# One block for the cross stage and the self-attention, with the attention's work cut in another way

**Profile.** How to read it: one execution, slowest core, us unless ns; L and a number is a source line. 1 busy time by engine, 2 the same in 40 slices (tenths; PEclk the granted TensorE clock), 3 DMA queues, 4 the chain that set the end, 5 groups by cost and what they waited for, 6 DMA issues and landing times. The chain is left out here.

```text
span 1460.5 us, 20492 instructions
## 1 busy us (share of the span) xinstructions
PE 1353.9 (93%) x6242; PEld 1079.0 (74%) x6242; DVE 1028.4 (70%) x1382; ACT 734.8 (50%) x1248; POOL 632.7 (43%) x495
## 2 busy tenths in 40 slices
PE   4998979999999999999999999999999999987257
PEld 3776768888888888788888888888888887864233
DVE  6746895867576857786768676767776764686877
ACT  2735554554455444544654465445544552553544
POOL 2514753564355434643564346334733551243410
PEclk9999989999999999999999999999999999998558
DMA  5592324452444242423542353335333535674000
GB/s 201 162 336 89 95 66 130 137 163 58 134 141 149 75 127 94 155 73 121 159 134 82 118 164 117 102 102 180 99 108 102 179 105 202 238 215 123 1 1 29
DMA packets 117499, 184.95 MB, mean 127 GB/s; under 512 B 11416, under 2 KB 48792, under 8 KB 117424
## 3 DMA queue, kind: packets, MB, share of 16 engines
q1 hardware_dynamic: 107072, 159.75, 33.8%
q0 software_dynamic: 7040, 19.40, 5.4%
q10 hardware_dynamic: 3312, 4.98, 0.9%
HBM read 150.02 MB, written 36.70 MB: 128 GB/s over the span
## 5 line engine op out<-in xcount | busy, mean ns | idle before, releaser
L91 PE MATMUL psum<-aq_hi,ct_hi 128*128 128x512 f32 (+1 forms) x832 | 327.7, 394 | 17.2 <-DVE ct_lo L554 16.8
L92 PE MATMUL psum<-aq_lo,ct_hi 128*128 128x512 f32 (+1 forms) x832 | 325.8, 392 | 0.0
L93 PE MATMUL psum<-aq_hi,ct_lo 128*128 128x512 f32 (+1 forms) x832 | 325.8, 392 | 0.0
L634 POOL TENSOR_TENSOR acc<-scores,acc 128x512 f32<-128x512 f32 (+1 forms) x176 | 270.0, 1534 | 90.5 <-ACT scores L522 80.8
L91 PE MATMUL psum<-p_hi,nat_hi 128*128 128x512 f32 x768 | 304.2, 396 | 3.5 <-DVE ostage L619 3.5
L93 PE MATMUL psum<-p_hi,nat_lo 128*128 128x512 f32 x768 | 300.2, 391 | 0.0
L92 PE MATMUL psum<-p_lo,nat_hi 128*128 128x512 f32 x768 | 299.6, 390 | 0.0
L569 DVE TENSOR_TENSOR mx<-scores,mx 128x512 f32<-128x512 f32 (+1 forms) x176 | 144.2, 819 | 178.1 <-ACT scores L517 177.9
L517 ACT ACTIVATE scores<-psum 128x512 f32<-128x512 f32 (+1 forms) x208 | 124.2, 597 | 269.3 <-PE psum L93 268.5
L554 DVE TENSOR_TENSOR ct_lo<-rawt,ct_hi 128x512 fp32r<-128x512 f32 (+1 forms) x205 | 204.7, 999 | 42.1 <-ACT ct_hi L509 42.0
L589 DVE TENSOR_TENSOR p_lo<-scores,p_hi 128x512 fp32r<-128x512 f32 x192 | 183.5, 961 | 49.4 <-ACT p_hi L530 26.9
(11 more groups left out here) (203 smaller groups left out, 1491.3 us busy)
## 6 DMA issues: line engine op xcount, KB each, us to landing
rawt<-in_ctx_t SPq DMA_DIRECT2D x193, 256.0 KB, 3.1
nat_raw<-in_ctx SPq DMA_DIRECT2D x96, 256.0 KB, 3.4
ctx_sums<-ostage POOLq DMA_DIRECT2D x16, 1024.0 KB, 7.6
aq_raw<-in_L_ffn_w SPq DMA_DIRECT2D x64, 256.0 KB, 3.0
sums_raw<-ctx_sums SPq DMA_DIRECT2D x32, 512.0 KB, 9.3
absorbed_q<-stage SPq DMA_DIRECT2D x32, 448.0 KB, 6.8
aq_raw<-absorbed_q SPq DMA_DIRECT2D x56, 256.0 KB, 3.5
rawt<-in_ctx_t ACTq DMA_DIRECT2D x15, 256.0 KB, 4.8
```

The source lines that it names most:

```text
L91: mm(out, wh, xh, start=first, stop=False)
L92: mm(out, wh, xl, start=False, stop=False)
L93: return mm(out, wl, xh, start=False, stop=last)
L634: pool.tensor_tensor(acc[0:r, :], scores[0:r, half, k, :], before, ALU.add).then_inc(s_sum, 1)
```

**Timings so far.**

| | us |
|---|---|
| median of 3 executions (1457.89 to 1461.35) | 1460.29 |
| the profiled execution's own time | 1462.11 |
| its span in the profile | 1460.5 |
| TensorE busy | 1353.9 (93%) |
| VectorE (DVE) busy | 1028.4 (70%) |
| ScalarE (ACT) busy | 734.8 (50%) |
| GpSimd (POOL) busy | 632.7 (43%) |

**Computes.**

```python
# x (8, 64, 512), ctx (8, 1601, 512)
xn = LN(LN(x)) * gamma + beta                      # cross attention, 16 heads of 64
q, (k, v) = xn @ w_q, split(ctx @ w_kv)
x = x + tanh(gate) * (softmax(q * 64**-0.5 @ k.T) @ v @ w_out + b_out)

xb = bf16(LN(x))                                   # self-attention, 16 heads of 32, bf16 products
q, k, v = (bf16(xb @ W + b) for W, b in ((Wq, bq), (Wk, bk), (Wv, bv)))
q, k = rope(q), rope(k)                            # pairs (even, odd) turned by cos, sin of the position
att = softmax(where(causal, bf16(q @ k.T) * 32**-0.5, -inf))
x = x + bf16(bf16(bf16(att) @ v) @ Wo + bo)

h = gelu((Q(LN(x)) @ Q(w1).T + b1) * scales)       # 512 -> 2048
x = x + (Q(h) @ Q(w2).T + b2) * scales             # 2048 -> 512
```

**Patch.** The self-attention's block is gone: `self_attention` now returns one function for each engine, and these run behind the cross stage's own in the same block. The product with `w_out` goes one row tile after the other (`wo_tile`), and norm, transposes and q/k/v products of earlier tiles are put between its tiles; the bias of `w_out` is added to x ahead of the last unit's output. The causal mask is put into the score banks by a matmul with the identity, and the scale of the scores moves into the exponential. Scores are computed in 64 x 64 blocks, one batch each (32 matmuls of a tile, and 4 for the mask, in place of 16), kept in this form, and transposed two heads at a time (8 transposes for 16); the product with v takes 32 matmuls for 16, and needs v with its two halves of the partitions swapped, which ScalarE copies. Bias and rotation of q and k are one set of instructions on VectorE, and the division is VectorE's too; GpSimd only makes the mask. ScalarE calls Sqrt, Exp and Gelu once on a dummy element where their tables are to be loaded. In the cross attention, unit 1's first three loads are issued together at k = 9, and `v_nat_tail` moves to k = 8. Memory places of the tiles change with it. The core of the diff:

```diff
         before = prologue(nc, A, sem, mem, M, banks, dram)
-        attention(nc, A, sem, mem, M, banks, dram, before)
-        self_attention(nc, A, sem, mem, M, banks, psum, dram)
+        attention(nc, A, sem, mem, M, banks, psum, dram, before)
         ffn(nc, A, sem, mem, M, banks, dram)
...
-        if half == 0:
-            v_nat_tail(dve, b)
...
+            if half == 0 and k == 8:
+                v_nat_tail(dve, b)
...
             if k + 5 < KT:
                 load_rawt(act, 0, 0, k + 5)
-            elif 9 <= k < 12:
-                load_rawt(act, 0, 1, (k - 8) % 3)
+            elif k == 9:
+                for i in (1, 2, 0):
...
+    def x_bias(dve):
         dve.wait_ge(s_x, 16 * RT + 16)
...
-        dve.wait_ge(s_yb, RT)
-        dve.wait_ge(s_st, 16 * UNITS)
-        link = M["chain"].on(dve)
-        for t in range(RT):
-            dve.wait_ge(s_y, t + 1)
-            link(dve.scalar_tensor_tensor(out=x1[:, t, :], in0=banks[4 + t], scalar=gate[:, 1:2], in1=xr[:, t, :],
-                                          op0=ALU.mult, op1=ALU.add))
-            link(dve.bn_stats(M["stats"][:, t, :], x1[:, t, :]))
+
+    def x_out(dve, link, t):
+        dve.wait_ge(s_y, t + 1)
+        if t == 0:
+            dve.wait_ge(s_yb, RT)
+            dve.wait_ge(s_st, 16 * UNITS)
+        link(dve.scalar_tensor_tensor(out=x1[:, t, :], in0=banks[4 + t], scalar=gate[:, 1:2], in1=xr[:, t, :],
+                                      op0=ALU.mult, op1=ALU.add))
+        link(dve.bn_stats(M["stats"][:, t, :], x1[:, t, :]))
 
     def cross_pe(pe):
...
-        def product(j, t):
-            rows = slice(t * P, (t + 1) * P)
-            return split3(pe.matmul, banks[4 + t][:, :], at_hi[:, j, rows], at_lo[:, j, rows],
-                          wo_hi[:, j, :], wo_lo[:, j, :], j == 0, j == J - 1)
-
+
+    def wo_tile(pe, t):
+        rows = slice(t * P, (t + 1) * P)
         for j in range(J):
-            pe.wait_ge(s_wo_lo, j + 1)
-            pe.wait_ge(s_at_lo, 2 * (j + 1))
-            if j < J - 2:
-                for t in range(RT):
-                    product(j, t)
-        for t in range(RT):
-            for j in (J - 2, J - 1):
-                ins = product(j, t)
-            ins.then_inc(s_y, 1)
+            if t == 0:
+                pe.wait_ge(s_wo_lo, j + 1)
+                pe.wait_ge(s_at_lo, 2 * (j + 1))
+            ins = split3(pe.matmul, banks[4 + t][:, :], at_hi[:, j, rows], at_lo[:, j, rows],
+                         wo_hi[:, j, :], wo_lo[:, j, :], j == 0, j == J - 1)
+        ins.then_inc(s_y, 1)
+
+    sa_sp, sa_act, sa_dve, sa_pool, sa_pe = self_attention(A, sem, mem, M, banks, psum, x_out, wo_tile, s_y, s_wo_lo, s_used)
 
     with nc.Block() as block:
...
             for n in range(EARLY_PIECES):
                 piece_low(dve, n)
+            x_bias(dve)
             for c in range(C):
                 v_out(dve, UNITS - 1, c)
             cross_dve(dve)
+            sa_dve(dve)
 
...
-    def rotate(eng, i, t):
-        pairs = qkv[:, t, i, :].rearrange("p (h f two) -> p h f two", f=F, two=2)
-        turned = rot[:, t, i, :].rearrange("p (h f two) -> p h f two", f=F, two=2)
-        even, odd = pairs[:, :, :, 0], pairs[:, :, :, 1]
-        cos, sin = (rope[:, a, :].unsqueeze(1).to_broadcast([P, SNH, F]) for a in range(2))
-        if t == 0:
-            eng.wait_ge(s_r, 16)
-        else:
-            eng.wait_ge(s_rot[i], 2 * t)
-        for n, (a, b) in enumerate(((even, cos), (odd, sin), (even, sin), (odd, cos))):
-            eng.tensor_tensor(products[:, i, n, :, :], a, b, ALU.mult).then_inc(s_prod[i], 1)
-        eng.wait_ge(s_prod[i], 4 * t + 4)
-        eng.tensor_tensor(turned[:, :, :, 0], products[:, i, 0, :, :], products[:, i, 1, :, :], ALU.subtract).then_inc(s_rot[i], 1)
-        eng.tensor_tensor(turned[:, :, :, 1], products[:, i, 2, :, :], products[:, i, 3, :, :], ALU.add).then_inc(s_rot[i], 1)
-
-    def normalise(eng, t, e):
-        if t >= 2:
-            eng.wait_ge(s_pt, 2 * (t - 1))
-        elif t == 0:
-            eng.wait_ge(s_pz, 1)
-        r = slice(SQ * e, SQ * (e + 1))
-        eng.tensor_tensor(pb[r, t % 2, :, SQ * e:SQ * (e + 1)], att[r, t % 2, :, :],
-                          small[r, t % 2, 2, :].unsqueeze(2).to_broadcast([SQ, SNH, SQ]), ALU.mult).then_inc(s_p[e], 1)
-
...
-            def shift(t):
-                s = t % 2
-                dve.wait_ge(s_sc, 2 * (t + 1))
-                if t >= 2:
-                    dve.wait_ge(s_p[1], t - 1)
-                    dve.wait_ge(s_p[0], t - 1)
-                link(dve.scalar_tensor_tensor(out=att[:, s, :, :], in0=sc[:, s, :, :], scalar=float(SDH ** -0.5),
-                                              in1=mask[:, :].unsqueeze(1).to_broadcast([P, SNH, SQ]),
-                                              op0=ALU.mult, op1=ALU.add))
-                link(dve.tensor_reduce(small[:, s, 0, :], att[:, s, :, :], AX.X, ALU.max))
-                dve.tensor_tensor(att[:, s, :, :], att[:, s, :, :], small[:, s, 0, :].unsqueeze(2).to_broadcast([P, SNH, SQ]),
-                                  ALU.subtract).then_inc(s_sub, 1)
-
-            def divide(t):
-                s = t % 2
-                dve.wait_ge(s_exp, t + 1)
-                link(dve.tensor_reduce(small[:, s, 1, :], att[:, s, :, :], AX.X, ALU.add))
-                dve.reciprocal(small[:, s, 2, :], small[:, s, 1, :]).then_inc(s_inv, 1)
-                dve.wait_ge(s_inv, t + 1)
-                normalise(dve, t, 0)
-
-            def ffn_norm(tiles):
...
-            def scores(t):
-                pe.wait_ge(s_rtc, t + 1)
-                if t:
-                    pe.wait_ge(s_sc, 2 * t)
-                else:
...
-            def p_transposes(t):
-                for e in range(2):
-                    pe.wait_ge(s_p[e], t + 1)
-                if t:
-                    pe.wait_ge(s_ptc, 2 * t)
-                for hd in range(SNH):
-                    ins = pe.transpose(banks[4 + hd // 8][:, (hd % 8) * SQ:(hd % 8 + 1) * SQ].bitcast(BF16), pb[:, t % 2, hd, :], ident[:, :])
-                    if hd % 8 == 7:
-                        ins.then_inc(s_pt, 1)
-
-            def p_v(t):
-                if t:
-                    pe.wait_ge(s_yc, t)
-                pe.wait_ge(s_v, t + 1)
-                for hd in range(SNH):
-                    pe.wait_ge(s_ptc, 2 * t + hd // 8 + 1)
-                    ins = pe.matmul(banks[6][:, hd * SDH:(hd + 1) * SDH], pt[:, t % 2, hd, :], qkv[:, t, 2, hd * SDH:(hd + 1) * SDH],
-                                    start=True, stop=True)
-                ins.then_inc(s_y, 1)
-
...
+    def sa_pool(pool):
+        pool.wait_ge(s_used, J * C)
+        pool.memset(causal[:, :], 0.0).then_inc(s_mask, 1)
+        for e in range(2):
+            pool.wait_ge(s_mask, 1 + e)
+            r = slice(SQ * e, SQ * (e + 1))
+            pool.affine_select(out=causal[r, :], in_=causal[r, :], compare_op=ALU.is_ge, fill=MASKED, base=0,
+                               pattern=[[-1, SQ]], channel_multiplier=1).then_inc(s_mask, 1)
+        pool.wait_ge(s_mask, 3)
+        pool.tensor_copy(mask[:, :, :], causal[:, :].unsqueeze(1).to_broadcast([P, 4, SQ])).then_inc(s_mask, 1)
+
+    def sa_dve(dve):
+        link = M["chain"].on(dve)
+
+        def normed(t):
+            x_out(dve, link, t)
+            norm_from_stats(dve, link, M, slice(t, t + 1))
+            dve.tensor_scalar(h[:, t, :], x1[:, t, :], M["mv"][:, t, 0:1], M["std"][:, 1, t:t + 1],
+                              ALU.subtract, ALU.mult).then_inc(s_h, 1)
+
+        def bias_and_rotate(t):
+            dve.wait_ge(s_flat, 3 * (t + 1))
+            if t == 0:
+                dve.wait_ge(M["s_sw"], 128)
+                dve.wait_ge(s_r, 16)
+            else:
+                dve.wait_ge(s_rot, 2 * t)
+            dve.tensor_tensor(qkv[:, t, :, :], flat[:, t % 2, :, :], bias[:, 0:3, :], ALU.add).then_inc(s_biased, 1)
+            dve.wait_ge(s_biased, t + 1)
+            pairs = qkv[:, t, 0:2, :].rearrange("p i (h f two) -> p (i h) f two", f=F, two=2)
+            turned = rot[:, t, :, :].rearrange("p i (h f two) -> p (i h) f two", f=F, two=2)
+            even, odd = pairs[:, :, :, 0], pairs[:, :, :, 1]
+            cos, sin = (rope[:, a, :].unsqueeze(1).to_broadcast([P, 2 * SNH, F]) for a in range(2))
+            for n, (a, b) in enumerate(((even, cos), (odd, sin), (even, sin), (odd, cos))):
+                dve.tensor_tensor(products[:, n, :, :], a, b, ALU.mult).then_inc(s_prod, 1)
+            dve.wait_ge(s_prod, 4 * (t + 1))
+            dve.tensor_tensor(turned[:, :, :, 0], products[:, 0, :, :], products[:, 1, :, :], ALU.subtract).then_inc(s_rot, 1)
+            dve.tensor_tensor(turned[:, :, :, 1], products[:, 2, :, :], products[:, 3, :, :], ALU.add).then_inc(s_rot, 1)
+
...
+        def shift(t):
+            s = t % 2
+            dve.wait_ge(s_sc, t + 1)
+            if t >= 2:
+                dve.wait_ge(s_p, t - 1)
```

(243 more changed lines are left out.)

300 lines of the change are left out of this document (115 added, 185 removed).

**Predicted.** TensorE was taken to bound the kernel up to the cross stage's last product, VectorE with the chain between engines behind it; 15 us (self-attention stage), 1 (Gelu table) and 3 (unit 1's loads) made 1460.3 - 19 = 1441 us, range 1434 to 1449.

**Effect.** The kernel needs nearly the same time, 0.42% less.

The changed kernel takes 1453.3 us (median of 9 executions, 1450.48 to 1455.9) where the kernel before takes 1461.35 us in the same runs: a ratio of 0.9958, 95% interval 0.9947 to 0.997. Two of the nine executions of the kernel before took 2782.14 and 3739.1 us; the ratio leaves them out, and the median of the other seven is 1460.29 us. So the change gains 7.0 us by the medians and 6 us by the ratio (4 to 8 by its interval), where 19 were forecast, and 1453.3 us lies outside the stated range.

What follows compares the result with a forecast made beforehand.

Steps and rivals of the forecast that it cites:

- another gain: Start of unit 1: loads issued sooner give 3 us, all on the path, since VectorE behind works without pause.
- The self-attention's 15 us: Stage from first tile of x to last maximum, 94 us before: three things together shorten it by 15 us.
- not 13: Self-attention: tile-by-tile order and bias with rotation on VectorE alone end the last rotation near 1351 us instead of 1364.
- not 2 to 3: Softmax and output: dropping the mask's instruction and the wait for GpSimd's division gives little more than 2 to 3 us.
- the forecast's chain through ScalarE: Softmax stretch: the chain from transposes to output through ScalarE sets the pace, at about 7 us a tile.
- Unit 1's loads: Start of unit 1, where TensorE stands 4.10 us: loads up to 6 us sooner close most of it, 3 us.
- The early table of Gelu: Feed-forward network: loading the Gelu table early gives 1 us.

Runs made afterwards that it cites:

- the three changes outside put back: Changed kernel with b_out's addition, the context tail's copy and unit 1's first loads (one each at k = 9, 10, 11) put back: 1442.15 us, ratio 0.9892.

**Why the prediction was wrong.**

Forecast were 19 us less, 1441 us in a range of 1434 to 1449; measured were 6 to 7 us less, 1453.3 us, a ratio of 0.9958. The main cause: two small instructions of VectorE outside the self-attention, which the change moved and to which the forecast gave no term, gave back some 13 us of what the rest gained: 11.9 us by the traces, 12.8 by the medians, 14 by the ratios. With both put back, and everything else of the change kept, the kernel takes 1440.53 us where the kernel before takes 1462.16 on the same chip, 20 to 22 us less.

- **The missing term, first half.** The forecast let the cross stage end where it had ended and began its sum there: the first tile of the output product should be done at 1310 us; its x was formed at 1322.3 us, and 9.9 us of that delay were there before the output product's first weights were touched. Of these, 6.0 us arise in the product of the sums with the value weights, and their cause is the addition of `b_out` to x, 2.73 us of VectorE. It had stood behind VectorE's work on the weights `w_out`, where VectorE then waited for TensorE over 9 us; the change puts it ahead of the last unit's output. From there VectorE is later against ScalarE, and its splits of the sums (the low parts of the pieces) fall together with the split that GpSimd makes of each fourth piece. Three splits take 5.5 to 5.7 us for 3.5. With the low parts of the heads (`heads_lo`, 1.41 us) that is 7.0 to 7.2 us a group, where TensorE needs 5.44. VectorE can't catch up, so the delay doesn't stay 2.73 us but is paid in each group: TensorE waits 8.7 us for the splits in place of 2.8. With the addition put back, and its load, memory and GpSimd's wait with it, the kernel took 1447.15 us. With these put back but the addition early it took 1451.84 us on the same chip, with waits of 8.7 us again; so it is VectorE's place, and not the loads, for 4.7 us of the medians and 5.7 us of this stretch.
- **The missing term, second half.** The copy of the context tail's high part, 1.4 us, stood ahead of VectorE's loop over the context tiles and was moved to its ninth step. In the first batch VectorE is 10 us behind TensorE there, since until 181 us it was still making the first unit's low parts; TensorE came to the last context tile's product at about 193.9 us and stood until 204.5 us, 10.63 us, where the copy used to be done at 184.1 us. A wait of 6.62 us further on went away for it, as VectorE could catch up. The net is a loss: with the copy alone put back the changed kernel took 1447.88 us, 5.4 less than 1453.3, and the old kernel with the copy alone moved took 1465.62 us for 1457.88. The description of the change names this move, and the sum has no term for it. The reason that the forecast gave for another gain, that VectorE works without pause behind unit 1's start, was nearly so (from 134 to 212 us it was busy 73 of 78 us, with a pause of 3.58), and was the reason to look at this move.
- **The self-attention's 15 us came out as a sum by luck: two of its parts missed in opposite ways.** From the first high part of `w_out` to the last maximum it takes 97.3 us for 113.7, 16.4 less; with the three changes outside put back the kernel gained 15.7 us. A bias with rotation takes VectorE 4.9 us (5 forecast). But the last rotation ended only 8.4 us sooner on this stretch's own clock (1365.56 - 1311.54 = 54.0 us behind the first high part, 62.4 before), not 13. VectorE waited 1.38, 2.89 and 2.52 us for ScalarE's copies of q, k and v. For the first two of these ScalarE was still at the swapped copies of v (1.28 us a tile) and at the load of the exponential's table (1.28 us). For the third it waited for TensorE: that had stood 3.85 us for the last transposed tile, its granted clock from 1350 to 1360 us was 0.66 on average, and this tile's twelve q, k and v products took 5.30 us where a tile at full clock takes 2.76. And what lies behind gained 8.1 us (51.3 to 43.2), not 2 to 3: a tile of the softmax went from 8.26 us to 5.3, not to the 7 of the forecast's chain through ScalarE, since the mask's 1.22 us and the wait of 1.85 us for GpSimd are both gone and the chain through the output followed closely.
- **Unit 1's loads.** Forecast were 3 us, from loads issued up to 6 us sooner. The tile that is needed first was issued 3.9 us sooner (101.49 us for 105.35), and TensorE's wait there fell by 1.0 to 1.9 us: 4.10, 3.91 and 3.50 us in the three traces with late loads, 2.21 to 2.48 in the five with early ones. What is left of it isn't the load: ScalarE, which had waited 1.82 us for this tile, now makes its high part at 108.44 us, straight behind its last copy of unit 0's scores. A gain in the kernel's time isn't shown: with the loads put back on top of the other two it took 1442.15 us for 1440.53, on two chips whose reference times differ by 4 us.
- **The early table of Gelu.** Forecast was 1 us. Between the last copy of the quantised activations and the first Gelu there are 1.43 us for 2.05: 0.6. The table's load, 1.28 us, stands behind those copies and is still paid; what went is the wait ahead of it. ScalarE had been idle for 6.37 us ahead of the copies, and a load placed there was not tried.

With both moved instructions put back the gain, 20 to 22 us, is near the 19 of the forecast. That too is luck: of its terms 13 came out as 8.4, 2 to 3 as 8.1, 3 as no shown gain and 1 as 0.6.

The Trainium skill, page "SBUF — State Buffer", section "Who interferes with whom", states the mechanism of the first point: a VectorE instruction with two inputs in SBUF contends with a GpSimd instruction that reads SBUF, and one of them waits for the whole of the other. The trace agrees, to a tenth of a us. In the changed kernel GpSimd's split was under way from 1268.19 us for 3.10 us, to 1271.29. VectorE's split before had begun at 1267.82 us and was done about 1.17 us later, when the next began at 1268.96 us; that one lasted 3.43 us. From 1271.29 us, 1.17 us more, what each of three undisturbed splits takes (3.50 us for all), is 1272.46; it ended at 1272.39. GpSimd waited too: its shortest split took 2.39 us, and the 0.7 us more are the time to the end of VectorE's split before. In the kernel before GpSimd's split starts in VectorE's last one of the group, so that GpSimd alone has to wait. The same page's exception, an instruction with at most one input in SBUF, outside the two-port modes, is in the trace too: the pair of `heads_lo`, which reads PSUM and SBUF, took 1.41 us at 1265.83 in the kernel before beside GpSimd's split of 1264.38 to 1267.59, and 1.41 us alone. No run took the split away from GpSimd, so that this mechanism rests on these times; that the early addition causes the long splits is shown by the runs.

**What to carry to other kernels.**

Price every moved instruction of a busy engine, however small, at its new place: who starts beside it, and how far the engine is behind its consumer at that moment; the same 2.73 us cost nothing visible in one place and 5 to 6 us in another. Where VectorE and GpSimd share a pipeline, look at the phase between them: a delay that makes their two-input instructions overlap can lengthen the period beyond the consumer's and so be paid in each turn. And count a large change by marks along the whole trace, not at the stage that it is about: here 16 us gained at the end and 12 lost ahead of it looked like a small effect. Take the scatter of a mark from several traces before a gain of 2 us is read from it.

**What the runs showed of the hardware.**

- VectorE alone turned 512 elements of q and k in 0.63 us an instruction (2.50 us for four), while beside GpSimd 256 elements took 0.86 us (3.42 for four): for this kind of work the second engine gave nothing.
- 32 small products a tile for the scores, and 32 for the product with v, in place of 16 larger ones each didn't set the pace even at the granted clock of 0.50: from 1370 to 1380 us TensorE was busy 4.01 us of 10 with 114 small instructions, and VectorE 9.53.
